# One fold per slot and an unheld start in a graph-convolution kernel

## The chip, the cores and the metric

One core of one Trainium2 chip runs the kernel. The metric is the device time of one execution in microseconds (us). The engines named here are TensorE (PE, matmul; PEld its weight loads), VectorE (DVE), ScalarE (ACT), GpSimd (POOL) and SyncE (SP). SBUF is the memory on the core, PSUM the memory that TensorE writes.

## The reference

The graph has 8192 nodes with 128 features; `x` is 8192 x 128, `adj` is 8192 x 8192, mostly zero, nonnegative.

```python
sim = jnp.tanh(adj * simlar)               # simlar is adj: tanh(adj^2)
filt = sim * (adj > 0)
vals, idx = jax.lax.top_k(filt, 350)       # per row; zeros stay out
new_adj = zeros.at[rows, idx].set(vals)    # a row with 350 or fewer entries is kept whole
h2 = jnp.tanh(x @ W_proj + b_proj)
feat = relu(new_adj @ (h2 @ W_gcn) + b_gcn)
out = layernorm(x + feat)
```

The kernel computes without a top-k as long as no row has more than 350 entries. It counts entries on the way (a bound for every row) and has an exact path behind a branch, `exact_rows`, which this input does not take.

## The kernel before, in words

**Setup.** From x the kernel makes `g = tanh(x W_proj + b_proj) W_gcn`, kept in SBUF as `g_sb` (8192 rows of 128, the stationary operand of the main product). It goes in 16 steps of 512 rows (`X_STEPS`). In step s TensorE transposes four 128 x 128 tiles of x into PSUM (line 488), ScalarE copies them to `x_t` (427), TensorE multiplies with `W_proj` (497, `PRE_BEHIND` = 2 steps later), ScalarE applies tanh into `h2_t` (435), TensorE multiplies with `W_gcn` (505, `G_BEHIND` = 4 steps later) and ScalarE copies the result into `g_sb` (439), over the x rows that were loaded there. `x_t` and `h2_t` lie in the third slot of the adjacency ring, so that slot can only be loaded when the setup is over (line 613). The first two adjacency loads wait for x's chunk 4 (611).

**x in.** SyncE issues the loads in `load_x_chunk`: per chunk of 1024 rows four DMAs of 128 KB in an interleaved order of rows. That order equals the order in which the adjacency's columns come out of VectorE's 32 x 32 transposes. Between them it issues eye, weights and constants. Every row of x is 512 bytes.

**Main loop.** Output rows go in 16 groups of 512 (`GROUPS`), last group of rows first. A group has 8 chunks of 1024 adjacency columns, numbered k over all groups (0 to 127). GpSimd loads two chunks at a time, a slot of 4 MB in 16 DMAs, into `a_tiles`, a ring of 3 slots (`load_wide`, 606). For a chunk, VectorE cuts negatives (333) and ScalarE squares (390), or VectorE does both in one pass (331: each eighth chunk, the first two, and the last group but one chunk). VectorE transposes in 32 x 32 blocks into `t_tiles`, a ring of 4 (`turn`, 335). ScalarE applies tanh in place (`filter`, 409). TensorE multiplies in `multiply` (525): 8 blocks of two matmul instructions, 128 x 512 each, accumulated in PSUM over the group.

**Counting.** TensorE folds the squares: `fold_chunk` (511) multiplies their upper halves, read as bf16, by a 128 x 32 matrix that sums four rows, 8 matmuls a chunk into one PSUM bank (of four, `k % 4`). ScalarE takes the sign of the sums of two chunks and adds up (`count_folded`, 403). The last group is counted exactly on ScalarE (`count_last_group`, 392) and not folded.

**Order of work.** Every engine runs its list in order, written out by hand, and waits on semaphores. ScalarE for chunk k: square(k), filter(k-1), every second chunk count_folded(k-3), in the second chunk behind a quarter relu(g-1). VectorE: square(k), turn(k-1), and in chunk 6 of a group `finish(g-1)` (299: adds x, layer-norm statistics), which waits for TensorE's `turn_back(g-1)` (536), issued in chunk 4. TensorE: fold_chunk(k), multiply(k-2). The first two filters stand inside ScalarE's setup loop (`head_steps`, 421 and 440): filter(0) at step 12, filter(1) at the last. A slot is loaded again when its chunks are folded and turned (615 to 620). VectorE's very first instruction (296) waits for the constants. SyncE loads `x_sb`, 256 KB of x per group for `finish`, and stores the output.

Of the kernel before, what the change touches and what calls it, by code (L numbers as in the profile page):

```python
# [7 lines left out]
BF16 = mybir.dt.bfloat16  # L8
# [6 lines left out]
D = 128  # L15
# [13 lines left out]
PRE_BEHIND, G_BEHIND = 2, 4  # L29
# [5 lines left out]
def build(nc, x, adj, w_proj, b_proj, w_gcn, b_gcn, eye, same_row, same_fold, fold, out):  # L35
# [11 lines left out]
    COUNTS = (GROUPS - 1) * CHUNKS // 2  # L47
# [3 lines left out]
    with ctx:  # L51
# [39 lines left out]
        x_all = g_sb  # L91
        x_t = a_tiles[:, A_RING - 1, 0:4, :]
        h2_t = a_tiles[:, A_RING - 1, 4:8, :]
# [9 lines left out]
        x_chunk_loaded = [sem(f"x_chunk_loaded{c}") for c in range(CHUNKS)]  # L103
# [140 lines left out]
        def _(sp):  # L244
            sp.dma_start(eye_sb[:, :], eye).then_inc(eye_loaded, 16)

            def load_x_chunk(c):

                w, u = divmod(c, 2)
                for q in range(4):  # L250
                    at = w * WIDE + q * RUN + u * QUARTER
                    sp.dma_start(x_all[32 * q:32 * q + 32, c, :, :],  # L252
                                 x[at:at + QUARTER, :].rearrange("(b r) d -> r b d", r=32))\
                        .then_inc(x_chunk_loaded[c], 16)

            for c in range(CHUNKS):
                load_x_chunk(c)
                if c == 1:
                    for dst, src in ((wp_sb[:, :], w_proj), (bp_sb[:, :], b_proj.rearrange("(d a) -> d a", a=1)),
                                     (wg_sb[:, :], w_gcn)):  # L260
                        sp.dma_start(dst, src).then_inc(weights_loaded, 16)
                if c == 3:
                    for dst, src in ((bg_sb[:, :], b_gcn.rearrange("(d a) -> d a", a=1)), (fold_sb[:, :], fold),
                                     (same_row_sb[:, :], same_row), (same_fold_sb[:, :], same_fold)):
                        sp.dma_start(dst, src).then_inc(consts_loaded, 16)

# [27 lines left out]
        def _(dve):  # L294
# [64 lines left out]
            V.tensor_reduce(bound[:, TILES:], work[:, 5, 0:COUNTS].rearrange("p (g c) -> p g c", c=CHUNKS // 2),  # L359
# [24 lines left out]
        def _(act):  # L384
            S = nc.scalar
            act.sem_inc(f_counted, 2)
# [34 lines left out]
            head_steps = (X_STEPS - 4, X_STEPS + G_BEHIND - 1)  # L421
            for s in range(X_STEPS + G_BEHIND):
                if s < X_STEPS:
                    act.wait_ge(xt_ready, s + 1)
                    if s >= 4:
                        act.wait_ge(pre_ready, s - 3)
                    S.activation(x_t[:, s % 4, :], work[:, s % 3, :], ACT.Copy).then_inc(xt_copied, 1)  # L427
                m = s - PRE_BEHIND
                if 0 <= m < X_STEPS:
                    if m == 0:  # L430
# [12 lines left out]

            for k in range(ALL):
# [7 lines left out]
                if k % 2 == 1 and 0 <= k - 3 < LAST:  # L452
                    count_folded(k - 3)
# [21 lines left out]
        def _(pe):  # L475
# [4 lines left out]
            for s in range(X_STEPS + G_BEHIND):  # L480
                if s < X_STEPS:
                    if s * TILES % BLOCKS == 0:
                        pe.wait_ge(x_chunk_loaded[s * TILES // BLOCKS], 64)
                    if s >= 3:
                        pe.wait_ge(xt_copied, s - 2)
                    for t in range(TILES):
                        c, b = divmod(s * TILES + t, BLOCKS)
                        ins = T.transpose(work[:, s % 3, t * D:(t + 1) * D], x_all[:, c, b, :], eye_sb[:, :])  # L488
                    ins.then_inc(xt_ready, 1)
                m = s - PRE_BEHIND  # L490
                if 0 <= m < X_STEPS:
# [5 lines left out]
                    T.matmul(work[:, 3 + m % 3, :], wp_sb[:, :], x_t[:, m % 4, :], start=True, stop=True)\  # L497
                        .then_inc(pre_ready, 1)
                m = s - G_BEHIND
                if m >= 0:  # L500
                    pe.wait_ge(h2_ready, m + 1)
                    if m >= 2:
                        pe.wait_ge(g_copied, m - 1)
                    for n in range(TILES):
                        ins = T.matmul(acc[:, m % 2, n * D:(n + 1) * D], h2_t[:, m % 4, n * D:(n + 1) * D],  # L505
                                       wg_sb[:, :], start=True, stop=True)
# [4 lines left out]
            def fold_chunk(k):  # L511

                wait_squared(pe, k)
                if k % 2 == 0:
                    pe.wait_ge(f_counted, k // 2 + 1)
                low = k % 2 * QUARTER
                upper = a_tiles[:, k // 2 % A_RING, :, :].bitcast(BF16).rearrange("p i (n two) -> p i n two", two=2)
# [40 lines left out]
            pe.wait_ge(f_counted, 2 + COUNTS)  # L558
# [29 lines left out]
        def _(pool):  # L588
# [17 lines left out]
            def load_wide(n):  # L606
# [3 lines left out]
                if n < A_RING - 1:  # L610
                    pool.wait_ge(x_chunk_loaded[CHUNKS // 2], 64)
                elif n == A_RING - 1:
                    pool.wait_ge(g_ready, X_STEPS)
                else:
                    done = 2 * (n - A_RING + 1)
                    if done <= LAST:
                        pool.wait_ge(folded, done)
                    else:
                        pool.wait_ge(a_counted, TILES * (done - LAST))
                    pool.wait_ge(turned, done)  # L620
# [54 lines left out]
```

## Time and profile before

| | |
|---|---|
| median of 3 runs (lowest, highest) | 1060.56 us (1060.09, 1061.55) |
| profiled execution: own time, span | 1061.04 us, 1059.3 us |
| mean granted TensorE clock | 0.988 |
| TensorE busy | 1019.8 us, 96% |
| VectorE, ScalarE, GpSimd busy | 930.9, 954.8, 809.1 us |
| main product (line 532) | 2048 matmuls, 911.3 us |
| fold (line 521) | 960 matmuls, 75.8 us |
| moved by DMA | 282.58 MB, mean 267 GB/s |

The span runs from the first to the last instruction; the execution's own time lies around it. Busy is time with an instruction in the engine; an engine that is not the bottleneck may idle at no cost. A matmul's end is modelled, so starts are safer to compare than ends. "Idle before" in brackets tells what ended an engine's wait.

### The profile page before, as it was taken

The page shows a single profiled execution, that of the slowest core. Times are in us where ns is not written, and L with a number is a line of the kernel's source. Part 1 is how long each engine was busy: PE and PEld are TensorE (multiplying, and loading weights), DVE is VectorE, ACT ScalarE, POOL GpSimd, SP SyncE. Part 2 cuts the span into 40 slices and gives each one's busy share as a digit, 9 for nine tenths or more (in the row PEclk, how much of TensorE's full clock was granted, in tenths as well). Part 3 has the DMA queues.
Part 4 walks back from the last instruction along what each step waited for, and adds up shares of the span by engine and source line. Part 5 has one row for each costly group of instructions (what it writes and reads, how often), then busy time and mean ns, then how long its engine had stood idle before and what let it go on. Part 6 is the DMA issues. An engine that isn't in the chain of part 4 may idle for free.

```text
span 1059.3 us, 9131 instructions
## 1 busy us (share of the span) xinstructions
PE 1019.8 (96%) x3301; PEld 432.9 (41%) x3301; DVE 930.9 (88%) x458; ACT 954.8 (90%) x482; POOL 809.1 (76%) x1075
## 2 busy tenths in 40 slices
PE   7498999999999999999999999999999999999995
PEld 5353344444444344444444444444444444444432
DVE  0549989999998989999898999989899998989992
ACT  5488999999999898999989898998989899899993
POOL 3368789979887888888788888978788797879301
PEclk9799999999999999999999999999999999999998
DMA  9959898979888897988889798888979888888601
GB/s 210 290 191 320 296 307 265 315 258 316 297 280 278 275 315 237 309 294 266 280 281 315 236 309 287 275 276 278 313 242 309 281 283 276 275 304 269 228 1 32
DMA packets 174256, 282.58 MB, mean 267 GB/s; under 512 B 83456, under 2 KB 108672, under 8 KB 174208
## 3 DMA queue, kind: packets, MB, share of 16 engines
q0 software_dynamic: 147456, 269.03, 75.8%
q1 hardware_dynamic: 26752, 12.93, 4.9%
q8 instruction: 28, 0.46, 0.2%
q14 instruction: 20, 0.16, 0.0%
HBM read 277.17 MB, written 4.19 MB: 266 GB/s over the span
## 4 chain that ended last, share of the span: by engine, by line
PE 79%; DVE 9%; ACT 3%; issue 3%; DMA 2%; POOL 2%; SPq 1%; ACTq 0%; POOLq 0%; DVEq 0%
PE acc L532 72%; PE work L521 6%; DVE t_tiles L338 4%; DVE a_tiles L331 3%; DMA a_tiles<-in_adj 2%; ACT t_tiles L412 2%; POOL a_tiles L624 2%; ACT a_tiles L390 1%; SPq L252 1%; DVE a_tiles L333 1%; PE acc L540 1%; PE acc L505 1%; PE work L497 0%; DMA g_sb<-in_x 0%; ACT work L407 0%
## 5 line engine op out<-in xcount | busy, mean ns | idle before, releaser
L532 PE MATMUL acc<-t_tiles,g_sb 128*128 128x512 f32 x2048 | 911.3, 598 | 4.8 <-ACT t_tiles L412 4.8
L624 POOL DMA_DIRECT2D a_tiles<-in_adj x1024 | 744.3, 735 | 190.7 <-PE work L521 92.2
L338 DVE STREAM_TRANSPOSE t_tiles<-a_tiles 128x4096 f32<-128x4096 f32 x128 | 568.0, 4438 | 48.3 <-ACT a_tiles L390 48.1
L532 PEld LDWEIGHTS acc<-t_tiles,g_sb 128*128 128x128 f32 x2048 | 379.0, 190 | 490.9 <-issue 482.0
L412 ACT ACTIVATE t_tiles<-t_tiles 128x4096 f32<-128x4096 f32 x128 | 462.2, 3611 | 66.5 <-DVE t_tiles L338 66.1
L390 ACT ACTIVATE a_tiles<-a_tiles 128x4096 f32<-128x4096 f32 x105 | 378.9, 3609 | 2.9 <-DVE a_tiles L333 2.9
L333 DVE TENSOR_SCALAR a_tiles<-a_tiles 128x4096 f32<-128x4096 f32 x105 | 237.5, 2262 | 5.2 <-DMA a_tiles<-in_adj 5.2
L331 DVE SCALAR_TENSOR_TENSOR a_tiles<-a_tiles 128x4096 f32<-128x4096 f32 x23 | 100.8, 4381 | 24.0 <-DMA a_tiles<-in_adj 24.0
L521 PE MATMUL work<-a_tiles,fold_bf 128*32 128x512 bf16 x960 | 75.8, 392 | 2.7 <-ACT a_tiles L390 1.9
L600 POOL TENSOR_TENSOR o_sb<-y_sb,mean 128x512 f32<-128x512 f32 x15 | 32.9, 2193 | 39.1 <-DVE var_eps L325 38.8
L407 ACT ACTIVATE work<-work 128x1024 f32<-128x1024 f32 x60 | 60.5, 1008 | 0.0
L521 PEld LDWEIGHTS work<-a_tiles,fold_bf 128*32 128x32 bf16 x960 | 14.6, 94 | 84.2 <-issue 77.6
L400 ACT ACTIVATE junk<-a_tiles 128x1024 bf16<-128x1024 f32 x32 | 33.4, 1044 | 2.8 <-DVE a_tiles L331 2.7
L497 PE MATMUL work<-a_tiles,wp_sb 128*128 128x512 f32 x32 | 19.6, 697 | 14.2 <-ACT a_tiles L427 14.2
L305 DVE TENSOR_TENSOR y_sb<-acc,x_sb 128x512 f32<-128x512 f32 x16 | 10.9, 682 | 15.5 <-PE acc L540 15.5
L505 PEld LDWEIGHTS acc<-wg_sb,a_tiles 128*128 128x128 f32 x128 | 17.6, 201 | 7.8 <-issue 7.1
L488 PE MATMUL work<-eye_sb,g_sb 128*128 128x128 f32 x64 | 11.3, 311 | 6.6 <-DMA g_sb<-in_x 6.6
L505 PE MATMUL acc<-wg_sb,a_tiles 128*128 128x128 f32 x128 | 17.5, 284 | 0.0
L604 POOL TENSOR_TENSOR o_sb<-o_sb,rstd 128x512 f32<-128x512 f32 x15 | 15.6, 1041 | 1.2
L417 ACT ACTIVATE feat<-acc,bg_sb 128x512 f32<-128x512 f32 x16 | 10.8, 674 | 5.3 <-PE acc L532 5.3
L435 ACT ACTIVATE a_tiles<-work,bp_sb 128x512 f32<-128x512 f32 x16 | 11.1, 691 | 5.0 <-PE work L497 4.9
L602 POOL TENSOR_TENSOR rstd<-var_eps,minus_half 128x4 f32<-128x4 f32 x15 | 15.5, 1035 | 0.0
(36 smaller groups left out, 107.6 us busy)
## 6 DMA issues: line engine op xcount, KB each, us to landing
a_tiles<-in_adj POOLq DMA_DIRECT2D x1024, 256.0 KB, 4.7
g_sb<-in_x SPq DMA_DIRECT2D x32, 128.0 KB, 3.4
x_sb<-in_x SPq DMA_DIRECT2D x16, 256.0 KB, 2.8
out_dram<-o_sb SPq DMA_DIRECT2D x16, 256.0 KB, 2.7
eye_sb<-in_eye SPq DMA_DIRECT2D x1, 64.0 KB, 1.8
wp_sb<-in_L_gnn_W_proj SPq DMA_DIRECT2D x1, 64.0 KB, 3.2
wg_sb<-in_L_gnn_W_gcn SPq DMA_DIRECT2D x1, 64.0 KB, 3.3
same_row_sb<-in_same_row SPq DMA_DIRECT2D x1, 64.0 KB, 2.8
```

The costliest lines, as they stand in the source:

```text
L331: V.scalar_tensor_tensor(a, a, 0.0, a, ALU.max, ALU.mult).then_inc(squared_v, 1)
L333: V.tensor_scalar(a, a, 0.0, None, ALU.max).then_inc(cut_ready, 1)
L338: V.transpose(t_tiles[:, k % T_RING, :].rearrange("p (b i r) -> p i b r", i=STRIPS, r=32), a_chunk(k).rearrange("p i (b r) -> p i b r", r= ...
L390: S.activation(a_chunk(k), a_chunk(k), ACT.Square).then_inc(squared_s, 1)
L400: S.activation(junk[:, t % 2], a_chunk(k)[:, t * many:(t + 1) * many, :], ACT.Sign, accum_out=a_count[:, c, t:t + 1]).then_inc(a_counted, 1)
L407: S.activation(sums, sums, ACT.Sign, accum_out=f_count[:, k // 2:k // 2 + 1]).then_inc(f_counted, 1)
L412: S.activation(t, t, ACT.Tanh).then_inc(filtered, 1)
L505: ins = T.matmul(acc[:, m % 2, n * D:(n + 1) * D], h2_t[:, m % 4, n * D:(n + 1) * D], wg_sb[:, :], start=True, stop=True)
L521: ins = T.matmul(work[32 * w:32 * w + 32, k % 4, :], fold_bf[:, :], upper[:, 2 * s:2 * s + 2, low:low + QUARTER, 1], start=(s < 4), stop=( ...
L532: ins = T.matmul(acc[:, g % 2, :], g_sb[:, c, b, :], t_tiles[:, k % T_RING, b * GROUP:(b + 1) * GROUP], start=(c == 0 and b == 0), stop=(c ...
L600: G.tensor_tensor(o, y, mean[:, :].unsqueeze(2).broadcast_to([D, TILES, D]), ALU.subtract)\
L624: pool.dma_start(a_tiles[32 * q + j:32 * q + 32:4, n % A_RING, :, :], strips[j::4, :, at:at + RUN]).then_inc(a_loaded[n % A_RING], 16)
```

## The change

The fold becomes one batch of 16 matmuls per slot, issued at the slot's second chunk, with a PSUM bank per slot; the count goes by slots. x comes in natural order, in four DMAs of 256 KB and three of 1 MB (each waited for as a whole). The interleaving is done where tanh writes `h2_t`, so the second product needs all four steps of a wide stretch (2048 rows) and `G_BEHIND` becomes 7. `x_t` is now the four tiles `feat`, `y_sb`, `o_sb`, `x_sb`, and `h2_t` lies in the fourth slot of `t_tiles`, so turn(3) waits for the setup. No adjacency load of the first three slots waits any more. Eye and weights are issued from ScalarE's queue, the constants behind all of x, the first `x_sb` load waits for the setup's first products. Both early filters stand behind ScalarE's setup loop.

```diff
-PRE_BEHIND, G_BEHIND = 2, 4
+PRE_BEHIND, G_BEHIND = 2, 7
...
-    COUNTS = (GROUPS - 1) * CHUNKS // 2
+    COUNTS = (GROUPS - 1) * WIDES
...
-        x_all = g_sb
-        x_t = a_tiles[:, A_RING - 1, 0:4, :]
-        h2_t = a_tiles[:, A_RING - 1, 4:8, :]
+        x_all = g_sb[:, :, :, :].rearrange("p (w u) b d -> p w (u b) d", u=2)
+        x_t = (feat, y_sb, o_sb, x_sb)
+        h2_t = t_tiles[:, T_RING - 1, :].rearrange("p (s m q r) -> p s m q r", s=2, q=4, r=32)
...
@@ SyncE
-            sp.dma_start(eye_sb[:, :], eye).then_inc(eye_loaded, 16)
...
-            for c in range(CHUNKS):
-                load_x_chunk(c)
...
+            for q in range(4):
+                at = q * GROUP
+                sp.dma_start(x_all[:, 0, q * TILES:(q + 1) * TILES, :],
+                             x[at:at + GROUP, :].rearrange("(t p) d -> p t d", p=D)).then_inc(x_first_loaded[q], 16)
+            for w in range(1, WIDES):
+                sp.dma_start(x_all[:, w, :, :], x[w * WIDE:(w + 1) * WIDE, :].rearrange("(t p) d -> p t d", p=D))\
+                    .then_inc(x_wide_loaded[w - 1], 16)
+            for dst, src in ((bg_sb[:, :], b_gcn.rearrange("(d a) -> d a", a=1)), (fold_sb[:, :], fold),
+                             (same_row_sb[:, :], same_row), (same_fold_sb[:, :], same_fold)):
+                sp.dma_start(dst, src).then_inc(consts_loaded, 16)
+
+            sp.wait_ge(pre_ready, X_STEPS)
...
@@ VectorE, turn(k)
+                if k == T_RING - 1:
+                    dve.wait_ge(g_ready, X_STEPS)
...
@@ ScalarE
-            act.sem_inc(f_counted, 2)
+            act.dma_start(eye_sb[:, :], eye).then_inc(eye_loaded, 16)
+            for dst, src in ((wp_sb[:, :], w_proj), (bp_sb[:, :], b_proj.rearrange("(d a) -> d a", a=1)),
+                             (wg_sb[:, :], w_gcn)):
+                act.dma_start(dst, src).then_inc(weights_loaded, 16)
+            act.sem_inc(f_counted, 4)
...
-            def count_folded(k):
-
-                act.wait_ge(folded, k + 2)
-                sums = work[:, k % 4:k % 4 + 2, :].rearrange("p s n -> p (s n)")
-                S.activation(sums, sums, ACT.Sign, accum_out=f_count[:, k // 2:k // 2 + 1]).then_inc(f_counted, 1)
+            def count_folded(n):
+
+                act.wait_ge(folded, n + 1)
+                sums = work[:, n % 4, :]
+                S.activation(sums, sums, ACT.Sign, accum_out=f_count[:, n:n + 1]).then_inc(f_counted, 1)
...
-                    if m >= 4:
-                        act.wait_ge(g_ready, m - 3)
-                    S.activation(h2_t[:, m % 4, :], work[:, 3 + m % 3, :], ACT.Tanh, bias=bp_sb[:, :]).then_inc(h2_ready, 1)
+                    if w >= 2:
+                        act.wait_ge(g_ready, 4 * (w - 1))
+                    S.activation(h2_t[:, w % 2, :, q, :], work[:, 3 + m % 3, :].rearrange("p (m r) -> p m r", r=32),
+                                 ACT.Tanh, bias=bp_sb[:, :]).then_inc(h2_ready, 1)
...
-                if s in head_steps:
-                    filter(head_steps.index(s))
+            for k in range(HEAD):
+                filter(k)
...
-                if k % 2 == 1 and 0 <= k - 3 < LAST:
-                    count_folded(k - 3)
+                if k % 2 == 0 and 0 < k <= LAST:
+                    count_folded(k // 2 - 1)
...
@@ TensorE
-                    if s * TILES % BLOCKS == 0:
-                        pe.wait_ge(x_chunk_loaded[s * TILES // BLOCKS], 64)
+                    w, q = divmod(s, 4)
+                    if w == 0:
+                        pe.wait_ge(x_first_loaded[q], 16)
+                    elif q == 0:
+                        pe.wait_ge(x_wide_loaded[w - 1], 16)
...
-                    pe.wait_ge(h2_ready, m + 1)
+                    w, n = divmod(m, 4)
+                    pe.wait_ge(h2_ready, 4 * w + 4)
...
-            def fold_chunk(k):
-
-                wait_squared(pe, k)
-                if k % 2 == 0:
-                    pe.wait_ge(f_counted, k // 2 + 1)
-                low = k % 2 * QUARTER
...
-                slices = STRIPS * QUARTER // GROUP
-                for s in range(slices):
-                    w = s % 4
-                    ins = T.matmul(work[32 * w:32 * w + 32, k % 4, :], fold_bf[:, :],
-                                   upper[:, 2 * s:2 * s + 2, low:low + QUARTER, 1], start=(s < 4), stop=(s >= slices - 4))
+            def fold_slot(n):
+
+                wait_squared(pe, 2 * n)
+                wait_squared(pe, 2 * n + 1)
+                pe.wait_ge(f_counted, n + 1)
+                upper = a_tiles[:, n % A_RING, :, :].bitcast(BF16).rearrange("p i (n two) -> p i n two", two=2)
+                for i in range(STRIPS):
+                    w = i % 4
+                    ins = T.matmul(work[32 * w:32 * w + 32, n % 4, :], fold_bf[:, :], upper[:, i, :, 1],
+                                   start=(i < 4), stop=(i >= STRIPS - 4))
                 ins.then_inc(folded, 1)
...
-                if k < LAST:
-                    fold_chunk(k)
+                if k % 2 == 1 and k < LAST:
+                    fold_slot(k // 2)
...
@@ GpSimd, load_wide(n)
-                if n < A_RING - 1:
-                    pool.wait_ge(x_chunk_loaded[CHUNKS // 2], 64)
-                elif n == A_RING - 1:
-                    pool.wait_ge(g_ready, X_STEPS)
-                else:
-                    done = 2 * (n - A_RING + 1)
-                    if done <= LAST:
+                if n >= A_RING:
+                    done = n - A_RING + 1
+                    if done <= COUNTS:
                         pool.wait_ge(folded, done)
...
-                    pool.wait_ge(turned, done)
+                    pool.wait_ge(turned, 2 * done)
```

## Rows read from the trace of the kernel before

**Rows 1.** Timeline, mid-kernel, TensorE: start us, busy us, engine, line, what, count.
```profile
521.74 0.60 PE L540 MATMUL acc<-eye_sb,feat 128*128 128x128 f32 x4
522.27 0.63 PE L521 MATMUL work<-a_tiles,fold_bf 128*32 128x512 bf16 x8
...
529.89 0.64 PE L521 MATMUL work<-a_tiles,fold_bf 128*32 128x512 bf16 x8
```

**Rows 2.** Timeline of the last group, TensorE.
```profile
951.91 0.60 PE L540 MATMUL acc<-eye_sb,feat 128*128 128x128 f32 x4
...
968.26 41.47 PE L532 MATMUL acc<-t_tiles,g_sb 128*128 128x512 f32 x96
1009.56 0.60 PE L540 MATMUL acc<-eye_sb,feat 128*128 128x128 f32 x4
```

**Rows 3.** The chain that ended last, 900 to 1060: start us, us, what.
```profile
961.55 4.38 DVE a_tiles L331
```

**Rows 4.** Timeline, mid-kernel, VectorE, then ScalarE; in brackets idle time and its releaser.
```profile
516.56 4.45 DVE L338 STREAM_TRANSPOSE t_tiles<-a_tiles 128x4096 f32<-128x4096 f32 x1 [0.38 <-ACT a_tiles L390]
522.37 0.69 DVE L305 TENSOR_TENSOR y_sb<-acc,x_sb 128x512 f32<-128x512 f32 x1 [1.37 <-PE acc L540]
...
512.92 3.61 ACT L390 ACTIVATE a_tiles<-a_tiles 128x4096 f32<-128x4096 f32 x1
```

**Rows 5.** Timeline of the first products and folds, TensorE.
```profile
62.96 1.09 PE L521 MATMUL work<-a_tiles,fold_bf 128*32 128x512 bf16 x16 [0.73 <-issue]
...
63.99 7.13 PE L532 MATMUL acc<-t_tiles,g_sb 128*128 128x512 f32 x16
...
71.05 0.63 PE L521 MATMUL work<-a_tiles,fold_bf 128*32 128x512 bf16 x8
...
71.61 7.13 PE L532 MATMUL acc<-t_tiles,g_sb 128*128 128x512 f32 x16
...
97.57 7.13 PE L532 MATMUL acc<-t_tiles,g_sb 128*128 128x512 f32 x16
```

**Rows 6.** Timeline of the setup: the first adjacency loads, then TensorE.
```profile
17.65 19.09 POOL L624 DMA_DIRECT2D a_tiles<-in_adj  x32 [16.79 <-DMA g_sb<-in_x]
...
31.42 1.02 PE L497 MATMUL work<-a_tiles,wp_sb 128*128 128x512 f32 x2
...
32.28 1.05 PE L505 MATMUL acc<-wg_sb,a_tiles 128*128 128x128 f32 x8
...
33.17 0.60 PE L488 MATMUL work<-eye_sb,g_sb 128*128 128x128 f32 x4
...
33.60 1.02 PE L497 MATMUL work<-a_tiles,wp_sb 128*128 128x512 f32 x2
...
52.36 2.07 PE L497 MATMUL work<-a_tiles,wp_sb 128*128 128x512 f32 x2 [14.22 <-ACT a_tiles L427]
...
57.52 1.05 PE L505 MATMUL acc<-wg_sb,a_tiles 128*128 128x128 f32 x8
```

**Rows 7.** DMA queues (packets, MB, engine share) of 14:20, 20:21, 24:30, 32:48, in this order.
```profile
q1 hardware_dynamic: 2884, 1.39, 113.8%
...
q1 hardware_dynamic: 229, 0.11, 63.6%
q0 software_dynamic: 96, 0.10, 44.4%
...
q0 software_dynamic: 641, 1.28, 80.9%
q1 hardware_dynamic: 683, 0.33, 25.7%
...
q0 software_dynamic: 3077, 5.53, 103.9%
```

**Rows 8.** The x_sb loads: us from issue to landing.
```profile
DMA to landing us min/median/max: 2.5/2.8/14.3
```

**Rows 9.** Busy time by stretch, 54 to 56; PEclk is the granted clock.
```profile
54.00:56.00 2.00, 2.00 (x10) 1.76 (x9) 2.00 (x2) 2.00 (x4) 0.00 (x0) 0.50 0.00 0
```

More of the change, by code:

```diff
@@ L102, in build @@
         consts_loaded = sem("consts_loaded")
-        x_chunk_loaded = [sem(f"x_chunk_loaded{c}") for c in range(CHUNKS)]
+        x_first_loaded = [sem(f"x_first_loaded{q}") for q in range(4)]
+        x_wide_loaded = [sem(f"x_wide_loaded{w}") for w in range(1, WIDES)]
         xt_ready = sem("xt_ready")
@@ L244, in _ @@
         def _(sp):
-            sp.dma_start(eye_sb[:, :], eye).then_inc(eye_loaded, 16)
[L247 to L254, printed above, removed]
-            for c in range(CHUNKS):
-                load_x_chunk(c)
[L258 to L265, printed above, removed]
+            for q in range(4):
[9 more added lines that the diff above has]
+            sp.wait_ge(pre_ready, X_STEPS)
             for g in range(GROUPS):
@@ L358, in _ @@
                             AX.X, ALU.add).then_inc(bound_step, 1)
-            V.tensor_reduce(bound[:, TILES:], work[:, 5, 0:COUNTS].rearrange("p (g c) -> p g c", c=CHUNKS // 2),
+            V.tensor_reduce(bound[:, TILES:], work[:, 5, 0:COUNTS].rearrange("p (g c) -> p g c", c=WIDES),
                             AX.X, ALU.add).then_inc(bound_step, 1)
@@ L426, in _ @@
                         act.wait_ge(pre_ready, s - 3)
-                    S.activation(x_t[:, s % 4, :], work[:, s % 3, :], ACT.Copy).then_inc(xt_copied, 1)
+                    S.activation(x_t[s % 4][:, :], work[:, s % 3, :], ACT.Copy).then_inc(xt_copied, 1)
                 m = s - PRE_BEHIND
                 if 0 <= m < X_STEPS:
+                    w, q = divmod(m, 4)
                     if m == 0:
@@ L486, in _ @@
                     for t in range(TILES):
-                        c, b = divmod(s * TILES + t, BLOCKS)
-                        ins = T.transpose(work[:, s % 3, t * D:(t + 1) * D], x_all[:, c, b, :], eye_sb[:, :])
+                        ins = T.transpose(work[:, s % 3, t * D:(t + 1) * D], x_all[:, w, q * TILES + t, :], eye_sb[:, :])
                     ins.then_inc(xt_ready, 1)
@@ L496, in _ @@
                         pe.wait_ge(h2_ready, m - 2)
-                    T.matmul(work[:, 3 + m % 3, :], wp_sb[:, :], x_t[:, m % 4, :], start=True, stop=True)\
+                    T.matmul(work[:, 3 + m % 3, :], wp_sb[:, :], x_t[m % 4][:, :], start=True, stop=True)\
                         .then_inc(pre_ready, 1)
@@ L500, in _ @@
                 if m >= 0:
-                    pe.wait_ge(h2_ready, m + 1)
+                    w, n = divmod(m, 4)
+                    pe.wait_ge(h2_ready, 4 * w + 4)
                     if m >= 2:
                         pe.wait_ge(g_copied, m - 1)
-                    for n in range(TILES):
-                        ins = T.matmul(acc[:, m % 2, n * D:(n + 1) * D], h2_t[:, m % 4, n * D:(n + 1) * D],
-                                       wg_sb[:, :], start=True, stop=True)
+                    for b in range(TILES):
+                        rows = h2_t[:, w % 2, n * TILES + b, :, :].rearrange("p q r -> p (q r)")
+                        ins = T.matmul(acc[:, m % 2, b * D:(b + 1) * D], rows, wg_sb[:, :], start=True, stop=True)
                     ins.then_inc(g_ready, 1)
@@ L609, in load_wide @@
                 strips = adj[(GROUPS - 1 - g) * GROUP:(GROUPS - g) * GROUP, :].rearrange("(i c) n -> c i n", c=32)
-                if n < A_RING - 1:
-                    pool.wait_ge(x_chunk_loaded[CHUNKS // 2], 64)
-                elif n == A_RING - 1:
-                    pool.wait_ge(g_ready, X_STEPS)
-                else:
-                    done = 2 * (n - A_RING + 1)
-                    if done <= LAST:
+                if n >= A_RING:
+                    done = n - A_RING + 1
+                    if done <= COUNTS:
                         pool.wait_ge(folded, done)
                     else:
-                        pool.wait_ge(a_counted, TILES * (done - LAST))
-                    pool.wait_ge(turned, done)
+                        pool.wait_ge(a_counted, 2 * TILES * (done - COUNTS))
+                    pool.wait_ge(turned, 2 * done)
                 for j in range(4):
```

4 lines of the change are left out of this document (1 added, 3 removed).

## The prediction

> **What bounds the kernel now.** I began with the busy shares: TensorE is at work for 96% of the span, so I asked where the other 4% lies and which part of its work is not the product. In mid-kernel it never rests: from one fold to the next, 522.27 to 529.89, a chunk takes 7.63 us [rows 1], 16 product matmuls and 8 fold matmuls. The last group has no folds, and there 96 product matmuls run from 968.26 to 1009.56 [rows 2], 6.88 us for 16. So a chunk's fold costs TensorE 0.75 us. Between its turns back 521.74 and 951.91 lie 7 groups: 61.45 us each [rows 1, 2].
>
> The chain of waits goes through TensorE up to 952 and then through VectorE, whose 4.38 us squares pace the last group [rows 3]; only the last products are TensorE's again. Time saved on TensorE before turn_back(13), at 951.91, moves the end one to one, as long as the feeding engines keep up. They are close: once a group VectorE waits 1.37 us for TensorE before `finish` [rows 4]; without it they would need 61.45 - 1.37 = 60.1 us a group.
>
> The rest is the start: multiply(0) comes at 63.99, multiply(4) at 97.57 [rows 5]. TensorE stood still for 14.2 us up to 52.36, because ScalarE had the tanh of chunk 0 in its order of work inside the setup and sat on it [rows 6].
>
> **Step 1, the fold once per slot.** The number of fold matmuls stays, 16 a slot; two batches become one. The trace has one batch of 16, for the first two chunks: 62.96 to the product at 63.99, 1.03 us, where 8 take 71.05 to 71.61, 0.56 [rows 5]. The 8 more cost 0.47, not another 0.75. A slot's folds then cost 0.75 + 0.47 = 1.22 instead of 1.49: 0.27 saved. Bounds: nothing (the second 8 cost 0.75 as well), or 0.75 (they hide entirely). I take 0.27, by the only batch of 16. Between multiply(4) and turn_back(13) TensorE folds chunks 7 to 116, 55 slots: 55 x 0.27 = 14.9 us. ScalarE's count comes as often as before at half the width; that shortens ScalarE alone.
>
> **Step 2, x against the adjacency.** Before, the first adjacency load waits for part of x and is issued at 17.65 [rows 6]. After, three slots (48 issues, 12.58 MB) go out from about 0.9. Their first bytes flow near 3 us after issue (17.65, then packets in 20 to 21 [rows 7]), so from about 4, and then x shares the DMA engines with them. Alone, x moves 1.39 MB in 6 us, 232 GB/s, and the adjacency 5.53 MB in 16 us, 346. Together, in 24 to 30, 683 packets of x's queue stand against 641 of the other: turn by turn, and since x's rows are 512 bytes it gets 0.33 MB in 6 us, 55 GB/s, against 1.28 MB, 213 GB/s [rows 7]. The x_sb load of 256 KB that was caught in this took 14.3 us, against a median of 2.8 [rows 8]; the new x DMAs have that load's form.
> At 213 GB/s the three slots fill 12.58 / 0.213 = 59 us, to 63. x has about 0.27 MB by 4 us (232 GB/s from about 2, less the weights' 0.2 MB), then 55 GB/s: wide 0 (1.05 MB) at 18, wide 1 (2.1 MB) at 37.5, wide 2 (3.15 MB) at 4 + 2.88 / 0.055 = 56.4, each seen about 1.2 later. Wide 3 has 0.37 MB by 63, its last 0.68 MB then take 3: seen at 67.5. The constants, issued behind it, land near 69, and VectorE's first instruction waits for them.
>
> **Step 3, the setup behind the late x.** A setup step on TensorE is 0.44 us of transposes, 0.86 of the first product and 0.89 of the second, 2.19 in all [rows 6]. TensorE works in order, so four whole steps stand behind its wait for wide 2: 8.8 us. It is idle for some 10 us before that. After its idle stretch of the old setup the granted clock was 0.50 (1.2 GHz) still in 54 to 56 [rows 9], and 52.36 to 57.52 went into work that takes 0.86 + 0.89 + 0.86 = 2.6 us at full clock [rows 6]. I add the same 2.5: 57.6 + 8.8 + 2.5 = 68.9. Wide 3 is there by then. Left are 4 transposes, 6 first products and, with G_BEHIND at 7, 11 second ones: 1.8 + 5.2 + 9.8 = 16.7 us. The setup ends at 85.6, where the first fold came at 62.96 before. The old stall of 14.2 us is gone, but x now makes TensorE wait longer.
>
> **Step 4, from there to multiply(4).** Both early tanh stand behind the setup. ScalarE: last copy 0.5, tanh(0) 86.1 to 89.6, multiply(0) 89.7. VectorE's passes take 4.4 us (a cut alone half of that); from 69 it reaches turn(0)'s end at 77.8 and turn(1)'s at 88.7, in time for tanh(1). ScalarE then needs 3.5 us a pass [rows 4]: tanh(1) to 93.1, square(2), a count, square(3) to 100.7, tanh(2), behind turn(2), 101.1 to 104.6, square(4), tanh(3) to 111.6, a count, square(5) to 115.7. multiply(3) ends at 118.5, one fold, multiply(4) at 119.8. Against 97.57 that is +22.2.
>
> **Step 5, what is hidden.** Eye and weights on ScalarE's queue: four issues of under 0.5 us and the table load, done before x's first 256 KB land near 5. SP's new wait before the first x_sb load delays nothing needed before group 1's `finish`. The scratch moved to `feat`, `y_sb`, `o_sb`, `x_sb` and ring slot 3 is free until group 0 ends; turn(3)'s new wait ends with the setup, before its square is there. Slot 3's load now waits for fold(0) and turn(1), about 89, and takes 12 to 17 us; VectorE wants it near 115. If that cover goes, each us late is a us of the end. The count's wait for its fold comes one chunk earlier on ScalarE, with square and tanh queued behind it and TensorE waiting for those: TensorE folds a slot right after its second square, two products before it needs the tanh, so I put it at nothing, and at worst at the 2 us by which step 4's tanh(7) precedes multiply(7).
>
> **Sum.** The profiled execution took 1061.04 us (span 1059.3), 0.5 above the median 1060.56. +22.2 at multiply(4), -14.9 up to turn_back(13), nothing after: +7.3. The feeders allow it: carried on, step 4's order has tanh(7) start 5 us ahead of multiply(7), and TensorE's new group of 61.45 - 4 x 0.27 = 60.4 us is no shorter than their 60.1. On the median's scale the forecast is 1060.56 + 7.3 = 1067.9.
>
> **Rivals.**
> (B) x is served ahead of its turn; the kernel gets faster. In 20 to 21 x's queue had 229 packets against 96 [rows 7]. That was as adjacency packets were only coming in, and 24 to 30 is turn by turn, so I doubt it. If a deep x queue got a third of 270 GB/s, 90, wide 2 lands at 37 and wide 3 at 49, the setup ends at 65.4; VectorE, starting at 50, then sets multiply(4) at 100.2: +2.6 - 14.9 = -12.3, 1048.3. It decides for faster as soon as multiply(4) comes before 97.57 + 14.9 = 112.5, that is, when the setup ends before 78.
> (C) The mixture is as fast as the adjacency alone, 346 GB/s, still four bytes to one: x has 70, wide 2 comes at 46, the setup's end at 73.7, 11.9 earlier than in the forecast: 1056.0. For it: nothing forces 2 KB and 512-byte rows to harm each other. Against it: 1.61 MB in the 6 us from 24 to 30, with both queues full [rows 7].
> The Trainium skill ("DMA: Bandwidth & Descriptors", Specifications) holds 512 bytes to be enough for line rate, which would make it case C. The trace disagrees: 232 GB/s with x's rows alone, 346 without them.
> (D) The batch of 16 saves nothing, since every fold matmul waits for its weights: +22.2, 1082.8. Against it: the batch at 62.96.
>
> **How the numbers follow.** A measurement of this kernel tells 0.2%, 2.1 us, from no change. Forecast 0.63, with its own range 1062 to 1073 (x at 50 to 60 GB/s moves the setup's end by some 5 us); B 0.12, C 0.14, D 0.11. Slower by over 0.2%: 0.54 of the forecast and D, 0.65. Within: 0.07 of the forecast and 0.04 of C, 0.11. Faster: B, 0.10 of C and 0.02 of the forecast, 0.24. The range reaches to the near edges of B and D: 1050 to 1076.
>
> **What would show it.** Steps 2 and 3: TensorE's setup comes in bursts, the idle time before them ended by x's DMA, the third burst near 58 us at half clock, the last second product near 85. Step 4: multiply(0) near 90, with tanh(0) in front of it. Step 1: one batch of 16 folds per slot, 15.0 us from batch to batch (2 x 6.88 + 1.22) where it was 15.26. If x has landed by 50, step 2 is wrong and the kernel faster; if batches stand 15.26 apart, step 1 is.

## The result: faster, against the forecast

The changed kernel takes 1033.65 us (median of 6 runs, 1031.61 to 1035.87), the kernel before beside it 1060.14 (6 runs): a ratio of 0.9747 [0.9733, 0.976]. The forecast was 1067.9 us with a range of 1050 to 1076. The time lies below the range: the kernel got faster where it was forecast to get slower.

| | before | after |
|---|---|---|
| profiled execution: own time, span | 1061.04, 1059.3 us | 1033.72, 1031.9 us |
| TensorE busy | 1019.8 us, 96% | 1004.2 us, 97% |
| main product | 911.3 us | 897.5 us |
| fold, 960 matmuls | 75.8 us | 65.4 us |
| multiply(4) starts | 97.57 | 89.12 |
| multiply(4) to turn_back(13) | 854.34 us | 835.58 us |
| turn_back(13) to the end of the span | 107.4 us | 107.2 us |

The last three lines split the span: -8.45 at the start, where the forecast had +22.2; -18.76 in the middle, where it had -14.9; nothing after. The start is off by 31 us, of the 35 us by which the forecast missed the profiled execution.

**The start.** TensorE's timeline of after, the lines that answer to [rows 5] and [rows 6] (start us, busy us, engine, line, what, count, in brackets idle time and its releaser):

```profile
18.62 1.12 PE L488 MATMUL work<-eye_sb,g_sb 128*128 128x128 f32 x4 [4.05 <-DMA g_sb<-in_x]
...
47.56 5.76 PE L507 MATMUL acc<-wg_sb,t_tiles 128*128 128x128 f32 x48
54.06 1.09 PE L520 MATMUL work<-a_tiles,fold_bf 128*32 128x512 bf16 x16 [0.73 <-issue]
57.52 15.70 PE L531 MATMUL acc<-t_tiles,g_sb 128*128 128x512 f32 x32 [2.37 <-ACT t_tiles L409]
73.14 1.09 PE L520 MATMUL work<-a_tiles,fold_bf 128*32 128x512 bf16 x16
...
88.10 1.09 PE L520 MATMUL work<-a_tiles,fold_bf 128*32 128x512 bf16 x16
89.12 14.00 PE L531 MATMUL acc<-t_tiles,g_sb 128*128 128x512 f32 x32
103.05 1.09 PE L520 MATMUL work<-a_tiles,fold_bf 128*32 128x512 bf16 x16
```

The wait of 4.05 us before 18.62 is TensorE's last one for x. From there its setup runs without a gap to 53.3, the end of the 48 instructions that start at 47.56. The forecast had a burst that starts near 58 and an end at 85.6. So from 18.62 on x was there before it was wanted; the next view says why. DMA queues of after in 20 to 30 (packets, MB, share of the 16 engines), beside [rows 7]:

```profile
q0 software_dynamic: 868, 1.59, 53.6%
q1 hardware_dynamic: 860, 1.56, 52.3%
```

Turn by turn it is: 868 packets of the adjacency (q0), 860 of x (q1). But x's packets are not its 512-byte rows. 1.56 MB in 860 packets is 1.8 KB each on the mean, where 0.33 MB in 683 were 0.5 KB each [rows 7]. So x has 156 GB/s, not 55, and both queues together 315, not the 270 of before's mixture. The adjacency's mean is 1.8 KB as well, but as a mean of unlike packets. The same view counts them by size:

```profile
DMA packets 1728, 3.15 MB, mean 315 GB/s; under 512 B 580, under 2 KB 580, under 8 KB 1728
```

A third of all the packets are tiny. In the trace's own list of packets q0's 868 are 388 of 4096 bytes and 480 of 8 or 4 bytes, q1's 860 are 760 of 2048 bytes and 100 of 4; the tiny ones are counted as turns too. Over the whole run the three 1 MB loads make 1536 packets of 2048 bytes, four rows of x in each.

With the waits for x over, multiply(0) hangs on the tanh that now stands behind the setup: TensorE waits 2.37 us for it before 57.52, as step 4 had it. Behind that a product waits for a feeder only once more, 1.51 us in the last group.

**The middle and the end.** Batches of 16 folds stand 14.95 us apart (88.10, 103.05 above), where two chunks took 15.26 [rows 1]. The last group's lines, which answer to [rows 2]:

```profile
924.70 0.60 PE L539 MATMUL acc<-eye_sb,feat 128*128 128x128 f32 x4
...
941.19 41.47 PE L531 MATMUL acc<-t_tiles,g_sb 128*128 128x512 f32 x96
982.50 0.60 PE L539 MATMUL acc<-eye_sb,feat 128*128 128x128 f32 x4
```

### The profile page after: what moved, and what is told of

The parts are those of the page before. It is cut to its first block, busy times and chain, and to the rows that moved or that the text cites. A ratio compares the mean times of both kernels' runs of the same rounds, so it can differ in the third digit from the quotient of the medians.

```text
span 1031.9 us, 9103 instructions
## 1 busy us (share of the span) xinstructions
PE 1004.2 (97%) x3301; PEld 443.1 (43%) x3301; DVE 928.5 (90%) x458; ACT 929.1 (90%) x482; POOL 808.7 (78%) x1075
## 4 chain that ended last, share of the span: by engine, by line
PE 90%; DVE 5%; issue 2%; DMA 2%; ACT 1%; SPq 0%; POOL 0%; POOLq 0%
PE acc L531 80%; PE work L520 6%; DVE t_tiles L331 2%; DVE a_tiles L322 2%; DMA g_sb<-in_x 2%; PE acc L507 1%; PE work L497 1%; ACT t_tiles L409 1%; PE acc L539 1%; PE work L488 1%; DVE a_tiles L324 0%; SPq L248 0%; DVE stats L301 0%; DVE y_sb L296 0%; DVE o_sb L361 0%
## 5 line engine op out<-in xcount | busy, mean ns | idle before, releaser
L531 PE MATMUL acc<-t_tiles,g_sb 128*128 128x512 f32 x2048 | 897.5, 596 | 4.0 <-ACT t_tiles L409 3.9
L531 PEld LDWEIGHTS acc<-t_tiles,g_sb 128*128 128x128 f32 x2048 | 384.4, 190 | 493.7 <-issue 484.5
L520 PE MATMUL work<-a_tiles,fold_bf 128*32 128x512 bf16 x960 | 65.4, 391 | 1.3 <-issue 1.3
L599 POOL TENSOR_TENSOR o_sb<-y_sb,mean 128x512 f32<-128x512 f32 x15 | 29.2, 1944 | 39.1 <-DVE var_eps L316 38.8
L520 PEld LDWEIGHTS work<-a_tiles,fold_bf 128*32 128x32 bf16 x960 | 19.9, 94 | 52.4 <-issue 37.2
L404 ACT ACTIVATE work<-work 128x512 f32<-128x512 f32 x60 | 34.7, 578 | 0.0
L507 PEld LDWEIGHTS acc<-wg_sb,t_tiles 128*128 128x128 f32 x128 | 16.2, 191 | 5.4 <-issue 5.0
L432 ACT ACTIVATE t_tiles<-work,bp_sb 128x512 f32<-128x512 f32 x16 | 11.0, 689 | 8.0 <-PE work L497 5.6
L488 PEld LDWEIGHTS work<-eye_sb,g_sb 128*128 128x128 f32 x64 | 9.5, 174 | 17.5 <-DMA g_sb<-in_x 10.4
L507 PE MATMUL acc<-wg_sb,t_tiles 128*128 128x128 f32 x128 | 16.3, 276 | 0.0
```

Source lines behind the costliest of these rows:

```text
L404: S.activation(sums, sums, ACT.Sign, accum_out=f_count[:, n:n + 1]).then_inc(f_counted, 1)
L507: ins = T.matmul(acc[:, m % 2, b * D:(b + 1) * D], rows, wg_sb[:, :], start=True, stop=True)
L520: ins = T.matmul(work[32 * w:32 * w + 32, n % 4, :], fold_bf[:, :], upper[:, i, :, 1], start=(i < 4), stop=(i >= STRIPS - 4))
L531: ins = T.matmul(acc[:, g % 2, :], g_sb[:, c, b, :], t_tiles[:, k % T_RING, b * GROUP:(b + 1) * GROUP], start=(c == 0 and b == 0), stop=(c ...
```

## The experiments

All times are medians in us with the ratio to the kernel before on the same chip and its 95% interval; where there is one run, there is no interval. Differences between two runs are of medians taken on several chips, on which the kernel before took 1059.5 to 1060.7 us, so they are good to about 1 us. Each edit is against the changed kernel unless the text says otherwise; "..." marks what is left out, and remarks behind # are not in the kernels.

### x256 and x512: the same x in smaller loads

```diff
             for w in range(1, WIDES):
-                sp.dma_start(x_all[:, w, :, :], x[w * WIDE:(w + 1) * WIDE, :]...).then_inc(x_wide_loaded[w - 1], 16)
+                for h in range(4):                    # x512: 2 for each 4
+                    tiles, at = 4 * TILES // 4, w * WIDE + h * WIDE // 4
+                    sp.dma_start(x_all[:, w, h * tiles:(h + 1) * tiles, :],
+                                 x[at:at + WIDE // 4, :]...).then_inc(x_wide_loaded[w - 1], 16)
...
-                        pe.wait_ge(x_wide_loaded[w - 1], 16)
+                        pe.wait_ge(x_wide_loaded[w - 1], 64)
```

> The changed kernel with x's three loads of 1 MB cut into twelve of 256 KB, the row order kept, each wide stretch still waited for as a whole. Theory 1 (the form of the load sets x's share): loads of 256 KB travel in packets of 512 bytes, the 1 MB loads in packets of 2 KB (the new trace: 471 packets for 0.93 MB in 14 to 20), and the two queues are served turn by turn; x falls back to about 55 GB/s, the setup ends near 85 instead of 53, and the kernel takes about 1064 us. Theory 2 (x's deep queue is served first whatever its packets): no difference, 1034 us within 3.

> As x256 with six loads of 512 KB. Theory 1: if the packet grows with the number of rows per partition (4 rows 512 bytes, 8 rows 1 KB, 16 rows 2 KB), x gets about 100 GB/s, wide stretch 3 lands near 45 and the kernel takes 1042 to 1050 us; if 8 rows already make 2 KB packets, 1034. Theory 2: 1034 us.

x256: 1053.2, 0.9932 [0.9915, 0.9949]. x512: 1054.57, 0.9941 [0.9925, 0.9958]. Same bytes, same queue, same order of work; 19.6 and 20.9 us of the gain are gone. Theory 2 fails. Theory 1 has x256's direction and overstates it (1064 us and 55 GB/s), and in x512 neither of its two cases came true: 8 rows make no larger packet than 4. The queues of x256 in 20 to 30:

```profile
q0 software_dynamic: 1442, 2.63, 81.0%
q1 hardware_dynamic: 1442, 0.72, 25.9%
```

Again one to one, but x's packets are 0.5 KB, and x has 72 GB/s. x512 shows 1435 to 1438 packets, 2.61 and 0.73 MB. TensorE's timeline of x256 shows the price:

```profile
29.58 1.12 PE L491 MATMUL work<-eye_sb,g_sb 128*128 128x128 f32 x4 [11.41 <-DMA g_sb<-in_x]
...
44.75 1.12 PE L491 MATMUL work<-eye_sb,g_sb 128*128 128x128 f32 x4 [6.53 <-DMA g_sb<-in_x]
...
56.09 0.66 PE L491 MATMUL work<-eye_sb,g_sb 128*128 128x128 f32 x4 [0.78 <-DMA g_sb<-in_x]
...
67.51 5.76 PE L510 MATMUL acc<-wg_sb,t_tiles 128*128 128x128 f32 x48
...
109.07 14.00 PE L534 MATMUL acc<-t_tiles,g_sb 128*128 128x512 f32 x32
...
944.60 0.60 PE L542 MATMUL acc<-eye_sb,feat 128*128 128x128 f32 x4
```

Three waits for x come later than 18.62, where the changed kernel's last one ended; the setup ends at 73.3. That is rival C, whose sum put x at 70 GB/s and this end at 73.7. Behind multiply(4) nothing differs: 835.5 us from there to turn_back(13), at 944.60. So the load's form makes the whole of this difference, and a load of 512 KB over 128 partitions is not enough for the large packets.

### x64p: loads over half the partitions

```diff
             for w in range(1, WIDES):
-                sp.dma_start(x_all[:, w, :, :], x[w * WIDE:(w + 1) * WIDE, :]...).then_inc(x_wide_loaded[w - 1], 16)
+                for h in range(2):
+                    half = slice(h * D // 2, (h + 1) * D // 2)
+                    sp.dma_start(x_all[half, w, :, :],
+                                 x[w * WIDE:(w + 1) * WIDE, :]...[half]).then_inc(x_wide_loaded[w - 1], 16)
...
-                        pe.wait_ge(x_wide_loaded[w - 1], 16)
+                        pe.wait_ge(x_wide_loaded[w - 1], 32)
```

> The changed kernel with each 1 MB load of x cut into two of 512 KB by partitions: 64 partitions with 16 rows each, where x512 had 128 partitions with 8. Theory 12 (16 rows of a partition in one load make the 2 KB packets, the load's size does not matter): 2 KB packets, x and adjacency about equal in bytes, 1032 to 1037 us. Theory 13 (1 MB in a load makes them): 512-byte packets, x at about 70 GB/s, 1052 to 1056 us as x512.

x64p: 1062.14, 1.0023 [1.0012, 1.0035]: slower than both expectations, and with this form of load the change as a whole makes the kernel 0.2% slower. A partition still gets 16 rows, as in the changed kernel, yet the packets are 0.5 KB, and the mixture falls to 280 GB/s, x to 60:

```profile
q0 software_dynamic: 1189, 2.20, 83.3%
q1 hardware_dynamic: 1186, 0.60, 24.3%
```

The start now ends near the forecast's, though not by the same waits. x64p's TensorE, where the forecast had a third burst near 58, the setup's end at 85.6, multiply(0) at 89.7 and multiply(4) at 119.8:

```profile
46.95 1.12 PE L491 MATMUL work<-eye_sb,g_sb 128*128 128x128 f32 x4 [8.86 <-DMA g_sb<-in_x]
...
57.10 1.05 PE L510 MATMUL acc<-wg_sb,t_tiles 128*128 128x128 f32 x8
64.34 1.12 PE L491 MATMUL work<-eye_sb,g_sb 128*128 128x128 f32 x4 [6.18 <-DMA g_sb<-in_x]
...
77.84 5.77 PE L510 MATMUL acc<-wg_sb,t_tiles 128*128 128x128 f32 x48
...
87.81 15.70 PE L534 MATMUL acc<-t_tiles,g_sb 128*128 128x512 f32 x32 [2.37 <-ACT t_tiles L412]
...
119.42 5.85 PE L534 MATMUL acc<-t_tiles,g_sb 128*128 128x512 f32 x13
```

The setup ends at 83.6 (77.84 and the 48 instructions), multiply(0) starts at 87.81 and multiply(4) at 119.42. The third burst, that of wide 2, starts at 46.95, 11 us ahead of the forecast, and wide 3, which the forecast had there in time, makes TensorE wait 6.18 us more, up to 64.34. The work between the waits was priced well: 11.2 us from 46.95 to 58.15 for 8.8 + 2.5; 19.3 from 64.34 to the end for 16.7, the rest being a second stretch at half clock that the forecast did not have; 4.2 to multiply(0) for 4.1 and 31.6 from there to multiply(4) for 30.1. That these add up to the forecast's end within 2 us is partly luck: an x that came earlier and a wait that the forecast left out cancel.

### x1m64 and x2m: which size of which side

x's wide stretches 2 and 3 (2 MB) come as two loads of 1 MB over 64 partitions (32 rows in each), or as one of 2 MB over 128. Wide 1 stays one load of 1 MB over 128 partitions, and TensorE waits for wides 2 and 3 at once. The new lines of both runs:

```diff
+            both = x_all[:, 2:4, :, :].rearrange("p w t d -> p (w t) d")
+            rest = x[2 * WIDE:4 * WIDE, :].rearrange("(t p) d -> p t d", p=D)
...                                   # x1m64, for each half of the partitions
+                sp.dma_start(both[half], rest[half]).then_inc(x_wide_loaded[1], 16)
...                                   # x2m
+            sp.dma_start(both, rest).then_inc(x_wide_loaded[1], 16)
```

> The changed kernel with x's wide stretches 2 and 3 taken by two loads of 1 MB over 64 partitions each (32 rows a partition); wide 1 stays a 1 MB load over 128. Theory 14 (a load of 1 MB makes the 2 KB packets, whatever its shape): 2 KB packets for these two as well, x at 140 GB/s or more, complete near 33. Theory 15 (it takes all 128 partitions): 512-byte packets from wide 2 on, x at 60 to 72 GB/s, complete near 48 or later.

> The changed kernel with x's wide stretches 2 and 3 in one load of 2 MB over 128 partitions (32 rows a partition). If the packet grows on with the rows per partition: packets above 2 KB and x above 155 GB/s, complete before 31. If 2 KB is what a load of 1 MB or more gets: x at 155 GB/s, complete near 32. Products start 2 to 8 us later either way, since TensorE waits for both stretches at once.

One run each. x1m64 took 1062.0, x2m 1041.01 (before beside them 1060.34). Their queues in 20 to 30, first x1m64:

```profile
q0 software_dynamic: 1224, 2.30, 82.6%
q1 hardware_dynamic: 1225, 0.63, 24.6%
```

then x2m:

```profile
q0 software_dynamic: 873, 1.61, 53.8%
q1 hardware_dynamic: 808, 1.56, 51.9%
```

1 MB over 64 partitions goes in 0.5 KB packets, as theory 15 had it. 2 MB over 128 goes in packets of 1.9 KB on the mean, with the rate of the changed kernel; in the trace's list they are again of 2048 bytes, so 32 rows make no larger packet than 16. x2m is 7 us behind the changed kernel; TensorE waits 4.41 us for the double load before 32.16, where the changed kernel's waits for x were over. Of the forms tried, large packets were seen only with 128 partitions and 16 or 32 rows in each. The size of a load alone does not make them (1 MB over 64 does not), nor the rows of a partition (16 or 32 over 64 do not).

The traces show one more mark. Each load that goes in 2048-byte packets has an instruction MOVE_SHAPE ahead of it on SyncE; no other load of x has one. In x1m64 both kinds stand in one run, wide 1 (L250) and the two loads over 64 partitions (L256), and wide 1's 512 packets are the only large ones of SyncE's queue:

```profile
L256 SPq DMA_DIRECT2D g_sb<-in_x x2: 8977/9312/9648, 4.0 to 13.0; - x2
L250 SPq MOVE_SHAPE g_sb<-in_x x1: 127/127/127, 2.9 to 2.9; - x1
```

The changed kernel has three MOVE_SHAPE and 1536 large packets; before, x256, x512, x64p and bunheld have none of either. So the program as built issues these loads in another way. Whether that makes the packets large, or goes with them, no run here tests.

The Trainium skill ("DMA: Bandwidth & Descriptors", Rules for kernel authors) asks for 128 partitions and at least 1 MiB per DMA where the most bandwidth is wanted, and here the runs agree with both halves of it: the two forms that keep to it had 156 GB/s beside the adjacency, the four that fall short in one or the other (x256, x512, x64p, x1m64) 60 to 73.

### held and graded: the adjacency told to wait

```diff
+                if n == 0:                                        # held
+                    pool.wait_ge(x_wide_loaded[0], 16)
...
+                if n == 0:                                        # graded
+                    pool.wait_ge(x_first_loaded[3], 16)
+                elif n == 1:
+                    pool.wait_ge(x_wide_loaded[1], 16)
```

> The changed kernel, but GpSimd's first adjacency load waits until wide stretch 1 of x (the first 2 MB) has landed. Theory 3 (the unheld loads bring nothing, since VectorE's first instruction waits for the constants behind x until 35.3 us and TensorE lost 11.4 us waiting for x): x lands sooner, the setup ends near 47, products start 4 to 6 us earlier, about 1029 us. Theory 4 (the early adjacency is what the change gains at the start): products start 5 to 12 us later, 1039 to 1046 us.

> The changed kernel with the adjacency held back in grades: slot 0 waits for x's first 1 MB, slots 1 and 2 for wide stretch 2 of x. Theory 3 carried on (in held, TensorE's setup ended at 43 but VectorE got slot 0 only at 32.2, ScalarE waited 4.8 us for the turn of chunk 1): slot 0 lands near 25 and that wait goes without x being late, 1024 to 1026 us. Rival (slot 0 beside x makes x late again): 1029 us or more.

held: 1028.65, 0.9704 [0.9688, 0.972], theory 3's time. It beats both kernels; the changed one by 5.0 us. graded: 1028.45, 0.9703 [0.9687, 0.9719], the same, and 1024 to 1026 was missed. In held, x is alone from 10 to 14 and moves 290 GB/s in its large packets:

```profile
q1 hardware_dynamic: 592, 1.16, 105.3%
```

In the kernel before x alone had 232, in 512-byte packets [rows 7]. That is not the price of 512-byte packets. In held's 3 to 5, when x's first 256 KB loads and the weights (both over 128 partitions, in packets of at most 512 bytes) were all that moved, they had 321 GB/s:

```profile
DMA packets 1383, 0.64 MB, mean 321 GB/s; under 512 B 129, under 2 KB 1383, under 8 KB 1383
```

The 232 belong to loads of 128 KB over 32 partitions, where a 512-byte packet took 39 ns on the mean, for 28 here; which of the two, size or partitions, does it was not tried.

With x early, held's setup on TensorE ends at 43.0, and the feeders are late instead. held's timelines of TensorE, then VectorE:

```profile
37.25 5.76 PE L507 MATMUL acc<-wg_sb,t_tiles 128*128 128x128 f32 x48
...
47.22 15.70 PE L531 MATMUL acc<-t_tiles,g_sb 128*128 128x512 f32 x32 [0.45 <-ACT t_tiles L409]
...
67.31 15.70 PE L531 MATMUL acc<-t_tiles,g_sb 128*128 128x512 f32 x32 [2.88 <-ACT t_tiles L409]
...
83.95 6.28 PE L531 MATMUL acc<-t_tiles,g_sb 128*128 128x512 f32 x14
...
32.20 4.42 DVE L322 SCALAR_TENSOR_TENSOR a_tiles<-a_tiles 128x4096 f32<-128x4096 f32 x1 [8.90 <-DMA a_tiles<-in_adj]
```

VectorE gets its first adjacency at 32.20, after 8.90 us of waiting for it, and multiply(2) waits 2.88 us for the tanh that hangs on this. graded lets the first slot go 3.7 us earlier (8.00 for 11.70), but it shares the engines with x, and VectorE starts at the same time:

```profile
32.08 4.42 DVE L322 SCALAR_TENSOR_TENSOR a_tiles<-a_tiles 128x4096 f32<-128x4096 f32 x1 [5.29 <-DMA a_tiles<-in_adj]
```

### bunheld: the kernel before, with nothing held

Against the kernel before:

```diff
                 if n < A_RING - 1:
-                    pool.wait_ge(x_chunk_loaded[CHUNKS // 2], 64)
+                    pass
```

> The kernel before with the first two adjacency slots not held back, all else as before; x still comes in 32 loads of 128 KB over 32 partitions each. Theory 10 (x in 512-byte packets is served turn by turn with the adjacency, and at the mixed rate of 272 GB/s read in the kernel before it gets 55 GB/s): x is complete near 51, the setup ends near 62 as before, 1058 to 1062 us. Theory 11 (the mixed rate is 335 GB/s as in x256, and x gets 72 GB/s): x is complete near 43, the setup ends near 54, 1050 to 1054 us.

bunheld: 1068.54, 1.0075 [1.0058, 1.0092], 9.0 us slower than before. Neither expectation met the time. x's rate is 58 GB/s in a mixture of 280, near the forecast's 55 and 270:

```profile
q0 software_dynamic: 1205, 2.22, 83.1%
q1 hardware_dynamic: 1207, 0.58, 23.7%
```

The constants, behind x in part, come late as well: VectorE's first instruction waits until 44.14, and multiply(0) starts at 71.81 where it stood at 63.99 [rows 5]. So with x's old loads the hold was worth 9 us. Letting the adjacency go is a gain in neither kernel.

### tanhin: the first two tanh back inside the setup

```diff
+            head_steps = (X_STEPS - 4, X_STEPS + G_BEHIND - 1)
...
-            for k in range(HEAD):
-                filter(k)
+                if s in head_steps:                # in the loop of the setup
+                    filter(head_steps.index(s))
```

> The changed kernel with the first two tanh put back into ScalarE's setup loop, at step 12 and at the last step. Theory 7 (ScalarE would reach the first tanh near 39 us, wait for VectorE's turn until 44.3, and hold the setup up by that and the tanh's 3.5 us, of which 3.5 come back behind the setup): products start 5 to 6 us later, about 1039 us. Theory 8 (the setup has room for it): 1034. Theory 9 (it costs the 14 us that it cost before): 1048.

tanhin: 1039.25, 0.9799 [0.9782, 0.9815], theory 7's time: moving them out of the setup is worth 5.6 us. The old stall [rows 6] is back with a third of its size, the wait for ScalarE before 50.51, and behind it a product takes 2.08 us instead of 1.02, at a granted clock of 0.50 in 50 to 54. tanhin's ScalarE, then its TensorE:

```profile
46.35 3.62 ACT L409 ACTIVATE t_tiles<-t_tiles 128x4096 f32<-128x4096 f32 x1 [5.21 <-DVE t_tiles L331]
...
50.51 2.08 PE L498 MATMUL work<-y_sb,wp_sb 128*128 128x512 f32 x2 [5.19 <-ACT y_sb L424]
...
65.36 14.00 PE L532 MATMUL acc<-t_tiles,g_sb 128*128 128x512 f32 x32
```

### chunkfold and slotfold: the fold alone

chunkfold is the changed kernel with the fold and the count by chunks, as before; slotfold is the kernel before with both by slots, and nothing else. The edit of slotfold (chunkfold is its reverse, and both move the waits with it):

```diff
-            def fold_chunk(k):
+            def fold_slot(n):
...
-                if k < LAST:
-                    fold_chunk(k)
+                if k % 2 == 1 and k < LAST:
+                    fold_slot(k // 2)
...
-                if k % 2 == 1 and 0 <= k - 3 < LAST:
-                    count_folded(k - 3)
+                if k % 2 == 0 and 0 < k <= LAST:
+                    count_folded(k // 2 - 1)
```

> The changed kernel with the fold (and its count) per chunk again, all else as changed. Theory 5 (a batch of 16 costs TensorE 1.19 us where two of 8 cost 1.49, and TensorE is the bound): 55 slots x 0.30 = 16.5 us slower and 1 to 2 us more at the start, about 1051 us. Theory 6 (the feeding engines would have paced the groups anyway, so the fold's saving is mostly lost): under 8 us slower, below 1042.

> The kernel before with one part of the change alone: fold and count once per slot. Theory 5 (the batch saves TensorE 17.4 us between the products of chunk 4 and the turn back of group 13, as undoing it in the changed kernel showed, and TensorE is the bound in both): 1060.7 - 17.4, about 1043.5 us. Theory 6 (in the kernel before the feeding engines leave less room, 60.1 us a group against 61.45): at most half of it, 1051 or more.

chunkfold: 1053.25, 0.993 [0.9909, 0.9952]; the fold is worth 19.6 us in the changed kernel. slotfold: 1044.22, 0.9848 [0.9831, 0.9864]; 15.3 us in the kernel before. Theory 5 has both times to about 2 us, theory 6 neither. chunkfold's multiply(4) and turn_back(13):

```profile
90.95 4.56 PE L533 MATMUL acc<-t_tiles,g_sb 128*128 128x512 f32 x10
...
943.88 0.60 PE L541 MATMUL acc<-eye_sb,feat 128*128 128x128 f32 x4
```

They lie 852.93 us apart, 17.35 more than in the changed kernel: 0.315 us for each of 55 slots. slotfold has 96.27 and 935.04, 838.77 us, of which one fold's wait takes 2.24:

```profile
96.27 14.00 PE L530 MATMUL acc<-t_tiles,g_sb 128*128 128x512 f32 x32
...
120.59 1.90 PE L519 MATMUL work<-a_tiles,fold_bf 128*32 128x512 bf16 x16 [2.24 <-issue]
...
935.04 0.60 PE L538 MATMUL acc<-eye_sb,feat 128*128 128x128 f32 x4
```

## Why the prediction was wrong

**Step 2 failed**, in its sentence "the new x DMAs have that load's form". The turns were right: the two queues' packets stand one to one, within 1% in the changed kernel and in each experiment whose queues are shown but x2m (873 to 808). What a turn is worth to x was not. I took it from x_sb's loads of 256 KB [rows 8] and the old ones of 128 KB [rows 7], in packets of 512 bytes; the new loads of 1 MB go in packets of 2048. At 156 GB/s instead of 55, x's last 2.1 MB come while TensorE still works on what is there, and the late x on which steps 3 and 4 build does not happen. The prediction's own sign of this, x landed by 50, came: the constants, issued behind all of x, were there at 35.29. The mixture follows the form as well: 315 GB/s with large packets of x; with small ones 335 over 128 partitions and 280 to 293 over 64 or fewer, where I had 270 from before's loads.

The Trainium skill ("DMA: Bandwidth & Descriptors", Queues, rings and completion order) says that a DMA engine goes round its queues by whole packets of several descriptors. The turns agree (868 to 860, 1442 to 1442, 1189 to 1186); how many descriptors a packet of the profile holds, no run here shows. The question to ask was how many rows a packet of x holds; I had only asked how large a row is. The Trainium skill's rule of at least 1 MiB over 128 partitions ("DMA: Bandwidth & Descriptors", Rules for kernel authors) stood against my sum, and I weighed its 512 bytes for line rate instead. There my objection, "The trace disagrees", was a wrong reading too: 232 against 346 compares loads over 32 partitions with others, and held moves 321 in packets no larger than 512 bytes.

**Steps 3 and 4 priced the work rightly and had nothing to delay.** x64p, with x at 60 GB/s, bears out their terms between the waits: to 0.1 us in the setup, with the half clock's 2.5 us for each burst, and to 1.5 us behind it; its end within 2 us of the forecast's is partly luck, as said there. In the changed kernel x is not late. What is left of the two steps there is the tanh behind the setup: it ends TensorE's old stall, 5.6 us by tanhin, and costs the 2.37 us before multiply(0).

**Step 1 was right and undersized**: 0.315 us a slot for 0.27, 17.35 for 14.9 in 55 slots. The batch of 16 with the start of the next product was priced at 1.22 us; 14.95 less two chunks of 6.88 is 1.19. The other 1.4 of the 18.76 are about what before's folds lose in small waits for ScalarE's squares (1.9 us in 3 waits between 110 and 920; in the changed kernel one wait of 0.6 is left there); no run tests this part. Rival D, that the batch saves nothing, is out.

**Step 5 holds where the trace shows it**: VectorE's waits for TensorE before `finish` fall from 1.37 us [rows 4] to 0.5 at most, and no product waits for a feeder between multiply(0) and the last group. VectorE's first instruction waited for the constants until 35.29, not 69.

**Rivals.** C's arithmetic is that of x256, 1056.0 for 1053.2, and its 346 GB/s came out as 335. Its 2 KB for the adjacency is a mean of 4096-byte packets and tiny ones. B's direction came true, by another cause than the queue's depth: x got half the bytes, not a third, because its packets were as large as the other's on the mean. With the same queue and small packets, in x256, 19.6 of the 26.5 us gained are gone.

**Open.** Why packets are large for 16 and 32 rows in each of 128 partitions, and small for 8 rows there or any over 64, is not settled by these runs, beyond the mark of MOVE_SHAPE, nor is it known where between 8 and 16 rows it turns. Why small packets beside the adjacency move 335 GB/s over 128 partitions and 280 to 293 over 64 is open too.

## What to carry to other kernels

Where two queues share the DMA engines, read packets and bytes per queue and divide them: turns go by packets, so the queue with the small packets gets the small share. A mean can mix data packets with tiny ones, so look at the sizes too. Price a new load by the packets of its own form (partitions and rows in each), not by those of a smaller load of the same tensor, and if the trace has no such form, leave the range open to both. Hold back a bulk load that nobody needs yet, even so: held is 5 us faster than the changed kernel.

## What was not expected of the hardware

- The same 1 MB of x, with the same 512-byte rows, travels in packets of 2 KB or of 0.5 KB, as one load over 128 partitions or two over 64: 156 or 60 GB/s beside the same adjacency loads, and 28.5 us of the kernel's time.
- The Trainium skill ("DMA: Bandwidth & Descriptors", Specifications) puts the least transfer for line rate at 512 bytes. The traces bear it out in so far as small packets alone are no slower than large ones: 321 GB/s in packets of at most 512 bytes over 128 partitions, 290 in large ones (both held). Over 128 partitions it is beside the other queue that the small packets cost x its rate: 72 GB/s for 156.
- TensorE's granted clock was 0.50 (1.2 GHz) in 18 to 24 of the changed kernel, right behind its idle time before 18.62, and 0.99 in 24 to 30; a product at 19.53 takes 1.92 us, at 24.39 it takes 1.02.
